# One core, attention and a low-rank FFN: new durations in the plan, stacks in halves, gelu read from PSUM

### What is the reference?

```python
# x: (8, 1024, 256) f32; 16 heads of 16; FFN 256 -> 64 -> 1024 -> 64 -> 256
def attn(x):
    qkv = einsum('bsm,qhkm->qbhsk', x, w_qkv)
    scores = einsum('bhsk,bhtk->bhst', q, k) / sqrt(16)     # causal mask, softmax
    return einsum('bsd,md->bsm', concat_heads(softmax(scores) @ v), w_o)

def ffn(x):
    h = gelu((x @ U1) @ V1 + b1, approximate=True)
    return (h @ U2) @ V2 + b2

x = x + layernorm(attn(layernorm(x)))
x = x + layernorm(ffn(layernorm(x)))
```

### What was edited?

Eight tiles of a chunk get the gelu straight from PSUM, where before six of them got only the bias, and one instruction over 3072 columns did their gelu later. While a burst of these eight is under way, the planner lets no exponentials in between, and at most two banks of maxima and one of scores. The transfers that stack Q and K are two items of six, with semaphores of their own. The maxima are due two steps earlier. The planner's durations are replaced, and it adds 1295 ns where ScalarE's table changes.

```diff
-                        put(eng, "max", t - NS * (1 - n / NU) - 2, *unit)
+                        put(eng, "max", t - NS * (1 - n / NU) - 4, *unit)
...
-                    if f < NF - 2:
-                        put("ACT", "ffn", t + 15 + f / 2, "hid", r, c, f)
-                put("ACT", "ffn", t + 19, "gelu", r, c)
+                    put("ACT", "ffn", t + 15 + f / 2, "hid", r, c, f)
...
-                        put("SP", "parts", t_in + 20 + 14 * (n // 2), "stack", g, r)
+                        for half in ("stackq", "stackk"):
+                            put("SP", "parts", t_in + 20 + 14 * (n // 2), half, g, r)
...
-            if kind == "stack":
+            if kind in ("stackq", "stackk"):
                 g, r = a
-                return [("SP", ("spill", 2 * (g // 2) + 1, r)), ("SP", ("spill", 2 * (g // 2), r)),
+                return [("SP", ("spill", 2 * (g // 2) + (kind == "stackk"), r)),
                         ("PE", ("scores", r - 1, NS * (g + 1) - 1, banks(NS - 1) - 1))]
...
-                    return {512: 998, 384: 783, 256: 571, 128: 356}[width(item[2] % NS)[1]]
+                    return {512: 880, 384: 668, 256: 455, 128: 242}[width(item[2] % NS)[1]]
...
-                return {"xT": 218, "attT": 218, "x2T": 218, "o": 218, "m": 109, "hid": 1190, "back": 1010, "low": 431,
-                        "qk": 431, "v": 431, "wo": 431, "res": 431}[kind]
+                return {"xT": 218, "attT": 218, "x2T": 218, "o": 218, "m": 120}.get(kind, 862)
...
-                return {"hid": 586, "gelu": 6600, "m": 180}.get(kind, 480)
+                return {"hid": 570, "m": 160}.get(kind, 485)
...
-                return {"stats": 338 + (280 if item[-1] % TC == TC - 1 else 0), "norm": 430, "o": 720, "m": 260,
-                        "res": 680}[kind]
+                return {"stats": 326 + (416 if item[-1] % TC == TC - 1 else 0), "norm": 323, "o": 630, "m": 205,
+                        "res": 608}[kind]
...
-                    over = len(mine) + count - HELD[group(item)]
+                    most = {"max": 2, "scores": 1}.get(group(item)) if burst() else None
+                    over = len(mine) + count - (most or HELD[group(item)])
...
+        def burst():
+
+            queue, at = line["ACT"]["ffn"], head["ACT"]["ffn"]
+            return at < len(queue) and queue[at][1][0] == "hid" and queue[at][1][3] > 0
...
+                    if eng == "ACT" and name == "scores" and burst():
+                        continue
...
+            if eng == "DVE" and name.startswith("norm"):
+                start = max(start, clock["POOL"])
...
+                if eng == "ACT" and item[0] in ("scores", "hid") and item[0] != table:
+                    table = item[0]
+                    start += 1295
...
-                    nc.scalar.activation(hid[:, f, :], bank("hid", r, c, f), ACT.Identity,
+                    nc.scalar.activation(hid[:, f, :], bank("hid", r, c, f), ACT.Gelu_apprx_tanh,
                                          bias=b1s[:, f:f + 1]).then_inc(freed("hid", r, c, f), 1)
...
-                nc.scalar.activation(hid[:, 0:NF - 2, :], hid[:, 0:NF - 2, :],
-                                     ACT.Gelu_apprx_tanh).then_inc(gelu_done, 1)
...
-            def stack(g, r):
+            def stack(which, g, r):
...
-                for dst, which, parted in ((qst, 0, Q_STACK), (kst, 1, K_STACK)):
-                    await_item(sp, spilled[2 * tile + which], ("spill", 2 * tile + which, r), 16)
-                    rows = scratch[tile, which, h0 * DK:(h0 + QUAD) * DK].rearrange("(j p) a n -> a p j n", p=DK)
-                    for n, part in enumerate(parted):
-                        sp.dma_start(dst[n * DK:(n + 1) * DK, g, :, :], rows[part]).then_inc(stacked[g], 16)
+                await_item(sp, spilled[2 * tile + which], ("spill", 2 * tile + which, r), 16)
+                rows = scratch[tile, which, h0 * DK:(h0 + QUAD) * DK].rearrange("(j p) a n -> a p j n", p=DK)
+                for n, part in enumerate(HELD_PARTS[which]):
+                    sp.dma_start(dst[n * DK:(n + 1) * DK, g, :, :], rows[part]).then_inc(stacked[which][g], 16)
```

More of the change, by code:

```diff
@@ L30 @@
 JOBS = ("xT", "qk", "v", "m", "o", "attT", "wo", "x2T", "low", "hid", "back", "res")
-NUMBERED = ("load_in", "spill", "stack", "stats", "root", "norm", "add")
+STACKS = ("stackq", "stackk")
+HELD_PARTS = (Q_STACK, K_STACK)
+NUMBERED = ("load_in", "spill", "stackq", "stackk", "stats", "root", "norm", "add")
 def build(nc, x, w_qkv_t, w_o_t, u1, v1, b1_t, u2, v2, b2, ident_in, out):
@@ L242, in started_by @@
                 return ([("DVE" if r == 0 and tile == 0 else "POOL", ("qk", r, tile, which, NC - 1))]
-                        + [("SP", ("stack", g, r - 1)) for g in (2 * tile, 2 * tile + 1)])
-            if kind == "stack":
+                        + [("SP", ("stackk" if which else "stackq", g, r - 1)) for g in (2 * tile, 2 * tile + 1)])
+            if kind in ("stackq", "stackk"):
                 g, r = a
-                return [("SP", ("spill", 2 * (g // 2) + 1, r)), ("SP", ("spill", 2 * (g // 2), r)),
+                return [("SP", ("spill", 2 * (g // 2) + (kind == "stackk"), r)),
                         ("PE", ("scores", r - 1, NS * (g + 1) - 1, banks(NS - 1) - 1))]
@@ L254, in started_by @@
                 r, g, i, kc, m = a
-                return [("SP", ("stack", g, r))] if eng == "PE" else [("PE", item), ("PE", ("m", *divmod(NQ * r + g - 2, NQ)))]
+                return [("SP", ("stackq", g, r)), ("SP", ("stackk", g, r))] if eng == "PE" else [("PE", item), ("PE", ("m", *divmod(NQ * r + g - 2, NQ)))]
             if kind == "scores":
@@ L269, in started_by @@
                 return [("PE", ("pv", r, NS * g + group_steps(c)[-1])), ("PE", ("o", n // NC // NQ, n // NC % NQ, n % NC))]
-            if kind == "gelu":
-                return [("PE", ("hid", *a, NF - 2))]
             if eng == "PE":
@@ L294, in started_by @@
                 if kind == "back":
-                    return [("ACT", ("gelu", r, a[1]))]
+                    return [("ACT", ("hid", r, a[1], NF - 1))]
                 if kind == "res":
@@ L329, in batch_of @@
             kind = item[0]
-            if kind in ("load_in", "load_res", "spill", "stack"):
+            if kind in ("load_in", "load_res", "spill", "stackq", "stackk"):
                 return item[-1]
@@ L342, in length @@
                 if kind == "pv":
-                    return {512: 998, 384: 783, 256: 571, 128: 356}[width(item[2] % NS)[1]]
+                    return {512: 880, 384: 668, 256: 455, 128: 242}[width(item[2] % NS)[1]]
                 if kind == "scores":
-                    return {512: 218, 384: 164}[width(item[2] % NS)[1] * len(heads(item[2] % NS, item[3]))]
+                    return {512: 217, 384: 164}[width(item[2] % NS)[1] * len(heads(item[2] % NS, item[3]))]
                 if kind == "max":
-                    return {512: 218, 384: 164}[keys(item[3], item[4]) * len(sharing(keys(item[3], item[4]), item[5]))]
-                return {"xT": 218, "attT": 218, "x2T": 218, "o": 218, "m": 109, "hid": 1190, "back": 1010, "low": 431,
-                        "qk": 431, "v": 431, "wo": 431, "res": 431}[kind]
+                    return {512: 217, 384: 164}[keys(item[3], item[4]) * len(sharing(keys(item[3], item[4]), item[5]))]
+                return {"xT": 218, "attT": 218, "x2T": 218, "o": 218, "m": 120}.get(kind, 862)
             if eng == "ACT":
                 if kind == "scores":
-                    return {512: 480, 384: 375}[width(item[2] % NS)[1] * len(heads(item[2] % NS, item[3]))]
-                return {"hid": 586, "gelu": 6600, "m": 180}.get(kind, 480)
+                    return {512: 477, 384: 370}[width(item[2] % NS)[1] * len(heads(item[2] % NS, item[3]))]
+                return {"hid": 570, "m": 160}.get(kind, 485)
             if eng == "DVE":
@@ L356, in length @@
                     n = keys(item[3], item[4])
-                    return {512: 630, 384: 500, 256: 365, 128: 255}[n] * len(sharing(n, item[5])) + 60 * item[4]
+                    return {512: 617, 384: 483, 256: 360, 128: 240}[n] * len(sharing(n, item[5])) + (
+                        {512: 54, 384: 54, 256: 90, 128: 130}[n] * item[4])
                 if kind == "qk":
-                    return 690 + (1300 if item[1] == 0 and item[2] == 0 else 0)
-                return {"stats": 338 + (280 if item[-1] % TC == TC - 1 else 0), "norm": 430, "o": 720, "m": 260,
-                        "res": 680}[kind]
+                    return 605 + (1200 if item[1] == 0 and item[2] == 0 else 0)
+                return {"stats": 326 + (416 if item[-1] % TC == TC - 1 else 0), "norm": 323, "o": 630, "m": 205,
+                        "res": 608}[kind]
             if eng == "POOL":
                 if kind == "qk":
-                    return 1800 if item[1] or item[2] else 0
-                return {"mask": 650, "root": 1300, "add": 750}[kind]
```

(48 more changed lines are left out.)

### What did one profiled run look like?

How to read it: one execution, slowest core, us unless ns; L and a number is a source line. 1 busy time by engine, 2 the same in 40 slices (tenths; PEclk the granted TensorE clock), 3 DMA queues, 4 the chain that set the end, 5 groups by cost and what they waited for, 6 DMA issues and landing times.

```text
span 1513.4 us, 25742 instructions
## 1 busy us (share of the span) xinstructions
PE 1393.9 (92%) x8288; PEld 650.6 (43%) x8288; DVE 1154.5 (76%) x4106; ACT 943.2 (62%) x1742; POOL 450.5 (30%) x640
## 2 busy tenths in 40 slices
PE   5789999999999998999989999999999999899975
PEld 3313445344543454433554335434454335434332
DVE  4598789967879867886879878798778777797533
ACT  2207766667667766666667666676667666576762
POOL 3204323332134321433224322344204332232232
PEclk9759999999999999999999999999999999999997
DMA  7903533432504444044441615244330344300100
GB/s 195 213 8 76 94 71 64 64 77 48 107 23 84 99 85 71 22 71 91 85 71 44 88 57 103 50 84 84 70 74 22 64 98 85 43 2 15 32 12 28
DMA packets 67013, 104.90 MB, mean 69 GB/s; under 512 B 12224, under 2 KB 37952, under 8 KB 66880
## 3 DMA queue, kind: packets, MB, share of 16 engines
q1 hardware_dynamic: 66880, 103.26, 35.1%
HBM read 69.14 MB, written 33.55 MB: 68 GB/s over the span
## 4 chain that ended last, share of the span: by engine, by line
PE 72%; DVE 14%; DMA 4%; issue 3%; ACT 3%; SPq 2%; POOL 1%; POOLq 0%; DVEq 0%; ACTq 0%
PE ps L671 16%; PE ps L650 15%; PE ps L635 13%; DVE ps L881 9%; PE ps L703 7%; PE ps L719 6%; PE ps L755 6%; DMA qst<-mrow 4%; PE ps L745 2%; PE ps L693 2%; PE ps L762 2%; SPq L1084 2%; PE ps L737 2%; DVE rmax L881 2%; PE ps L730 2%
## 5 line engine op out<-in xcount | busy, mean ns | idle before, releaser
L881 DVE CUSTOM_DVE_ANT_0 ps<-ps,mask 128x512 f32<-128x512 f32 (+3 forms) x1024 | 582.6, 619 | 189.2 <-PE ps L635 187.6
L787 ACT ACTIVATE prob<-ps 128x512 f32<-128x512 f32 (+1 forms) x1216 | 606.2, 595 | 175.5 <-PE ps L650 167.7
L635 PE MATMUL ps<-kst,qst 96*128 96x512 bf16 (+3 forms) x1536 | 445.1, 347 | 34.7 <-DVE rmax L881 23.0
L650 PE MATMUL ps<-qst,kst 98*128 98x512 bf16 (+3 forms) x1536 | 400.0, 335 | 30.3 <-DMA qst<-mrow 23.1
L1001 POOL TENSOR_SCALAR_AFFINE_SELECT prob<-prob 128x512 f32<-128x512 f32 x256 | 162.0, 636 | 651.1 <-ACT prob L787 649.4
L671 PE MATMUL ps<-prob,vaug 128*32 128x512 f32 (+3 forms) x3072 | 286.6, 492 | 2.3 <-ACT prob L787 1.0
L881 DVE CUSTOM_DVE_ANT_0 ps<-ps,mask,rmax 128x384 f32<-128x384 f32 (+3 forms) x512 | 255.7, 555 | 25.2 <-PE ps L635 21.1
L635 PEld LDWEIGHTS ps<-kst,qst 96*128 96x128 bf16 x1536 | 137.9, 99 | 261.8 <-issue 103.5
L650 PEld LDWEIGHTS ps<-qst,kst 98*128 98x128 bf16 x1536 | 140.5, 99 | 205.6 <-issue 63.4
L881 DVE DVE_READ_ACCUMULATOR2_ANT rmax<- 128x1 f32 x1536 | 217.0, 141 | 0.0
L671 PEld LDWEIGHTS ps<-prob,vaug 128*32 128x32 f32 x3072 | 81.0, 109 | 138.2 <-issue 116.0
(11 more groups left out here) (59 smaller groups left out, 1217.2 us busy)
## 6 DMA issues: line engine op xcount, KB each, us to landing
parts_scratch<-parts SPq DMA_DIRECT2D x32, 768.0 KB, 4.3
qst<-parts_scratch SPq DMA_DIRECT2D x192, 128.0 KB, 4.9
kst<-parts_scratch SPq DMA_DIRECT2D x192, 128.0 KB, 7.6
xin<-x_dram SPq DMA_DIRECT2D x16, 512.0 KB, 6.3
xres<-x_dram SPq DMA_DIRECT2D x8, 1024.0 KB, 8.4
out_dram<-y SPq DMA_DIRECT2D x16, 512.0 KB, 3.0
qst<-mrow SPq DMA_DIRECT2D x64, 8.0 KB, 1.9
wqkv<-w_qkv_t_dram SPq DMA_DIRECT2D x1, 768.0 KB, 7.1
```

The costliest lines, as they stand in the source:

```text
L635: mm = nc.tensor.matmul(bank("max", r, g, i, kc, m)[:, a * n:(a + 1) * n], qst[0:STACK, g, j, i * P:(i + 1) * P], kst[0:STACK, g, j, kc * ...
L650: mm = nc.tensor.matmul(bank("scores", r, s, m)[:, i * n:(i + 1) * n], kst[0:ROWS, g, j, kt * P:(kt + 1) * P], qst[0:ROWS, g, j, q0:q0 + n ...
L787: nc.scalar.activation(prob[:, slot % RING, js[0]:js[-1] + 1, 0:n], bank("scores", r, s, m)[:, 0:len(js) * n].rearrange("p (j n) -> p j n" ...
L881: ins = nc.vector.tensor_tensor_reduce(out=scored, in0=scored, in1=mask[:, m0:m0 + n], scale=1.0, scalar=row if kc else NEG, op0=ALU.add, ...
```

### What were the times without the change?

| what | before |
|---|---|
| median of 3 runs | 1516.97 us (1514.67 to 1517.33) |
| the profiled execution's own time | 1515.11 us |
| its span in the profile | 1513.4 us |
| mean granted TensorE clock | 0.938 |
| TensorE busy | 1393.9 us (92%) |
| VectorE busy | 1154.5 us (76%) |
| ScalarE busy | 943.2 us (62%) |
| GpSimd busy | 450.5 us (30%) |
| TensorE's share of the chain that ended last | 72% |

### What happened to the run time?

New time over old: 0.9272, so faster.

The changed kernel takes 1407.2 us, median of 4 runs (1406.44 to 1407.58); the kernel before, on the same chip, took 1515.82 us (1513.24 to 1517.33). The ratio is 0.9272, with a 95% interval from 0.9251 to 0.9294: faster by 7.3%, some 109 us.

A forecast was written before the change was run, and what follows sets the result against it. The prediction took TensorE to bound the kernel in the middle. From 1517 us it took 5 us for the gelu waits at the end and 15 us for the max rows, giving 1497 us, range 1466 to 1524.

The forecast's parts named there:

- A slower end: Whole kernel: slower by over 0.2%, chance 0.24; 1529 us if eight gelus and two table loads starve TensorE.
- The step that the wide gelu is off the path in the middle of the kernel: Middle: TensorE bounds, busy 191.07 of 200 us, so removing 44 us of ScalarE's wide gelu gains nothing there.
- The clock: Middle: TensorE's granted clock quoted as 0.95, with no term in the sum.
- The max rows: Transfer queue: split stacks and earlier maxima save two thirds of TensorE's 23.1 us of waits, 15 us.
- The end: Last two chunks: U2 products wait 10.7 us for the wide gelu; 2.7 us of each wait go, 5 us.
- The planner's new durations: Whole plan: durations nearer the trace than the old ones, given no term of their own.
- The starvation feared for the burst: Gelu bursts: exponentials off ScalarE 8.1 us, V1 products fill about 3.5; half the other 4.6 idle in 14 chunks adds 32 us.

### Why was the prediction right or wrong?

The main cause of the gain is that TensorE no longer runs short of work at the gelus (before, one of them ran over 3072 columns, the wide gelu) and at seven transfers of max rows, and that its clock therefore no longer falls to half there. In the whole span its idle time fell by 52.4 us, and the same 8288 products took 55.3 us less. The two sources were separated: the gelu's part alone (eight gelus straight from PSUM with the planner's rules for the burst) took the kernel from 1511.47 to 1452.38 us, the earlier due time of the maxima alone from 1514.97 to 1478.56. Together that is 95 of the 109 us. The rest, some 13 us, was not separated: the two were not run together without the other parts. On top of the other parts the gelu's part is worth more than alone, 67 us in place of 59: with it taken out again, the changed kernel took 1474.33 us.

The direction was right; 1497 us (1466 to 1524) was forecast and 1407.2 measured, so 20 us were forecast of 109. A slower end was given a chance of 0.24, but at its price, 1529 us, it lay outside the stated range. Point by point:

**The step that the wide gelu is off the path in the middle of the kernel.** This is the step that failed. It was read from busy shares between 600 and 800 us: TensorE 191 of 200 us, ScalarE 134. But of the 8.9 us that TensorE was idle there, 4.4 sat at two wide gelus and 4.1 at a wait for max rows, and in the same three places its clock fell. The gelu's part was put at 5 us, all of them at the end; alone it gave 59. ScalarE's timeline of the kernel before shows one such place, between two stretches of exponentials:

```profile
468.75 2.06 ACT L787 ACTIVATE prob<-ps 128x512 f32<-128x512 f32 x4
470.93 1.26 ACT L834 ACTIVATE hid<-ps,b1s 128x512 f32<-128x512 f32 x2
472.22 1.28 ACT L842 ACT_TABLE_LOAD   x1
473.51 1.26 ACT L842 ACTIVATE hid<-ps,b1s 128x512 f32<-128x512 f32 x2
474.67 2.76 ACT L846 ACTIVATE hid<-hid 128x3072 f32<-128x3072 f32 x1
477.45 1.28 ACT L787 ACT_TABLE_LOAD   x1
478.74 1.96 ACT L787 ACTIVATE prob<-ps 128x512 f32<-128x512 f32 x4
```

and its windows show what TensorE (the first busy figure) and its clock (0.55 in the fourth line, then 0.60) did:

```profile
472.00:474.00 2.00, 1.16 (x6) 0.30 (x5) 1.97 (x10) 1.97 (x3) 0.95 (x3) 1.00 0.96 239
474.00:476.00 2.00, 1.17 (x4) 0.38 (x4) 2.00 (x7) 2.00 (x3) 0.74 (x1) 1.00 1.13 182
476.00:478.00 2.00, 1.17 (x7) 0.61 (x6) 1.97 (x8) 1.98 (x2) 0.00 (x0) 1.00 1.09 131
478.00:480.00 2.00, 1.80 (x5) 0.43 (x6) 2.00 (x8) 1.99 (x4) 0.00 (x0) 0.55 1.08 130
480.00:482.00 2.00, 2.00 (x8) 0.62 (x6) 1.97 (x11) 0.70 (x2) 0.00 (x0) 0.60 1.08 130
```

The last V1 products ended at 471.75, and the exponentials resumed at 478.74, 7 us later. In those 7 us no product with V ran, and the banks of scores were not emptied; TensorE had little but products for the maxima, one whenever VectorE gave a bank back. It was busy 3.5 of 6 us, then its clock fell, and the U2 products behind began at the low clock. Over the whole run these products, which wait for the gelu, make up 26 of the 55 us that TensorE's products took less; before and after:

```profile
L755 PE MATMUL ps<-hid,u2s 128*64 128x512 f32 x256 | 84.5, 820 | 10.7 <-ACT hid L846 10.7
...
L762 PE MATMUL ps<-hid,u2s 128*64 128x512 f32 x256 | 58.5, 598 | 4.1 <-ACT hid L841 4.1
```

The kernel after, ScalarE at the same point of a chunk:

```profile
783.19 1.26 ACT L841 ACTIVATE hid<-ps,b1s 128x512 f32<-128x512 f32 x2 [1.69 <-PE ps L754]
784.47 1.28 ACT L794 ACT_TABLE_LOAD   x1
785.76 5.17 ACT L794 ACTIVATE prob<-ps 128x512 f32<-128x512 f32 x11
```

and the windows there:

```profile
780.00:782.00 2.00, 2.00 (x11) 0.99 (x9) 1.97 (x8) 1.26 (x2) 1.54 (x2) 1.00 0.00 0
782.00:784.00 2.00, 2.00 (x8) 0.80 (x8) 1.96 (x7) 0.81 (x2) 0.22 (x1) 1.00 0.45 184
784.00:786.00 2.00, 1.62 (x7) 0.48 (x5) 1.97 (x11) 1.97 (x3) 0.88 (x2) 1.00 0.94 230
786.00:788.00 2.00, 1.86 (x7) 0.59 (x7) 2.00 (x7) 2.00 (x5) 0.56 (x2) 1.00 1.11 176
```

Here the V1 products last nearly as long as the burst, with other products between them, and only 2.6 us pass from the last of them (783.14) to the next exponential (785.76). TensorE is busy 1.6 us or more of every 2, and its clock stays at 1.00. From the table load of the burst (773.33) on, the exponentials are off for 12.4 us, longer than the 7.8 us from the last pair of bias passes (470.93) before; what changed is that TensorE has its own work for that time.

The form needs the limits on banks, and the limits do nothing without the form. With the wide gelu put back in the changed kernel it took 1474.33 us; with the wide gelu under the burst's rules 1497.49; with the gelu from PSUM but without the lower limits on banks 1597.07. In that last run TensorE's fixed order has it wait for VectorE, maximum after maximum, and the V1 products come 10 to 21 us apart. Whether the gelu from PSUM would do without any rule, with exponentials let in between, is not shown: every run that had it kept the exponentials out of the burst.

**The clock.** The prediction quoted 0.95 and left it out of the sum, as if it were given. The same 8288 products took 55.3 us less, about as much as the idle time that went, 52.4 us. Of idle time alone one would have counted half the gain.

**The max rows, forecast at 15 us from split stacks and earlier maxima.** The mechanism was read rightly: rows ready, but issued behind twelve stack transfers. The credit and the size were wrong. With one stack of twelve put back in the changed kernel the time stayed, 1408.51 us; the due time of the maxima alone gave 36 us in the kernel before and took away all the waits. The sum counted two thirds of 23.1 us of waiting, and not the half clock behind six of the seven waits. One of them in the kernel before, 4.14 us long, with the clock at 0.50 behind it until 782 us:

```profile
776.40 1.89 PE L650 MATMUL ps<-qst,kst 98*128 98x512 bf16 x4 [4.14 <-DMA qst<-mrow]
```

**The end, forecast at 5 us.** The mechanism was right and the size too small. The sum took the wide pass, 2.7 us, off each of two waits; the two waits fell by 6.6 us together (10.7 to 4.1). Over the last two chunks, from their first V1 product to the end of the span, 53.0 us became 44.1, so 8.9 us went. The U2 products after the waits, 5.88 and 6.23 us long before, take 3.65 each: here too the clock had fallen. The first of the two, before and after:

```profile
1473.78 5.88 PE L755 MATMUL ps<-hid,u2s 128*64 128x512 f32 x16 [5.78 <-ACT hid L846]
...
1370.91 3.65 PE L762 MATMUL ps<-hid,u2s 128*64 128x512 f32 x16 [1.75 <-ACT hid L841]
```

**The planner's new durations, given no term.** Right for the changed kernel: with the old ones put back it took 1406.87 us. Alone, in the kernel before, they made it 14 us slower, 1525.12 us.

**The starvation feared for the burst, 32 us.** The fear was that eight gelus and two table loads in a row keep the exponentials off while TensorE runs out of products. It did not come. The prediction feared the limit of one bank of scores as part of the danger; the limits turned out to be what keeps it off. Without them it is real, and larger: 190 us against the changed kernel.

### What carries over to other kernels?

An engine that is busy two thirds of the time can still hold up the bottleneck: look at short windows around its longest uninterrupted stretch, and ask what independent work the bottleneck has left until it ends. Count a shortage of TensorE twice, as idle time and as the slow products behind it, and look at the granted clock in windows of a few us to see where it fell. In a kernel with fixed orders and few buffers, try each part of a change of the plan alone: here two parts alone carry 95 of 109 us, the two others can be put back, one at a time, without a change, and one of the carrying parts without its limits costs 82 us.

### What did the runs show of the hardware that was not expected?

TensorE's clock fell to half at the gelu without any long stop: in the place shown no wait of it was longer than 0.84 us, it was busy 58% of 6 us, and then the clock was 0.55. It was at 1.00 again between 482 and 484 us, while the U2 products ran without gaps. At the waits for the max rows it fell after a real stop, as the windows of the kernel before show:

```profile
592.00:594.00 2.00, 0.00 (x0) 0.00 (x0) 1.51 (x9) 0.23 (x1) 0.00 (x0) 1.00 1.08 126
594.00:596.00 2.00, 0.01 (x1) 0.01 (x1) 0.00 (x0) 0.00 (x0) 0.00 (x0) 0.56 1.11 233
596.00:598.00 2.00, 2.00 (x6) 0.98 (x7) 0.00 (x0) 1.31 (x3) 0.00 (x0) 0.50 0.06 12
```

The Trainium skill, page "TensorE: Matmul & The Clock Gate", knows both kinds: its section "HAM oscillation — how this bites in real kernels" has a kernel whose clock falls at each wait for a transfer, and "A second HAM failure mode: psum-queue depth-cycling" one where small gaps between groups of products are enough. The traces agree: the clock fell at six of the seven waits for the max rows and at 14 gelus.

In the kernel after, a change of ScalarE's table cost the load and no more: in the place shown the gelu ends at 784.45, the load begins at 784.47, and the first exponential begins at 785.76, 1.29 us later. The Trainium skill, page "ScalarE: Activation LUTs", section "What ACT_TABLE_LOAD costs", gives 1283 ns for the load, which agrees, and a drain of about 1380 ns on top, which does not show here; the measurement decides.
